# Softmax reciprocals of a two-layer graph-attention kernel turned as 16 columns and spread over the partitions through DRAM

### What does this kernel compute?

```python
# layer 0, x: (16, 512, 256), adj: (16, 512, 512)
h = einsum('bni,oi->bno', x, W_fc); f1, f2 = h @ a1, h @ a2
scores = leaky_relu(f1[:, :, None] + f2[:, None, :], 0.2)
attn = softmax(where(adj == 0, -1e9, scores), axis=2)
x = layernorm(x + elu(attn @ x))
# layer 1, 8 heads of 32
q, k, v = x @ Wq.T, x @ Wk.T, x @ Wv.T            # each (b, n, 8, 32)
scores = where(adj != 0, einsum('bqhd,bkhd->bhqk', q, k) / sqrt(32), -inf)
c = einsum('bhqk,bkhd->bqhd', softmax(scores), v).reshape(b, n, 256)
gate = sigmoid(concat([c, x]) @ Wg.T + bg)
out = layernorm(x + gate * x + (1 - gate) * c)
```

### Which lines change?

- The reciprocals of one half (4 heads, 4 query tiles: 16 columns of 128 queries) were spread by VectorE to 128 x 512 (`s_wide`), turned by four transposes and copied by ScalarE from PSUM to `recip_b` (128 x 512). Now the 16 columns themselves are turned by one transpose to 16 x 128, ScalarE copies those, a transfer sends them to a DRAM tensor (8 KB), and a second transfer reads each head's row of 512 back into its 32 partitions of `recip_b` (256 KB). `normalise` waits for that transfer. The last half of the last graph keeps the old way.
- Nearly all places in the timetable are new, as are the `misc` banks, and the waits for banks follow them. VectorE still makes 9 of the 32 copies of turned probabilities of a graph, but other ones.
- `y_out` shares the memory of `th`, so `tanh` waits for the store of the graph before.
- First graph: its third and fourth tiles behind the aggregation are worked singly, the fillers that TensorE runs in gaps (`keep_going`) are fewer (14, 18, 24 become 5, 16, 14), all packing of q and k is issued by SyncE, the first weights are loaded on SyncE, the identity matrix comes behind the first adjacency, and the second graph's features ahead of it.

```diff
-AT_LOAD_X = (-324,)
-AT_LOAD_ADJ = (-221,)
-AT_PACK = (-22, -16, -10, -4, 31, 38, 50, 44)
-AT_STORE = (286,)
...
-AT_TURN_RECIP = (102, 155)
...
-IDENT_IN, WEIGHTS_IN = -323, -220
-FIRST, LAST = -324, 286
-BY_VECTOR = (1, 2, 4, 6, 9, 16, 19, 20, 26)
...
+AT_LOAD_X = (-319,)
+AT_LOAD_ADJ = (-188,)
+AT_PACK = (-15, -9, -3, 3, 33, 15, 9, 21)
+AT_STORE = (298,)
...
+AT_TURN_RECIP = (95, 150)
...
+AT_SEND_RECIP = (106, 160)
+AT_SPREAD_RECIP = (112, 168)
+AT_NORMALISE = (116, 175)
...
+AT_RECIP = (84, 139)
...
+AT_COPY_RECIP = (99, 149)
...
+WEIGHTS_IN = -187
+FIRST, LAST = -319, 298
+BY_VECTOR = (0, 1, 4, 6, 7, 8, 11, 14, 16)
...
-BANK_Z = (0, 2, 1, 1)
-BANK_AGG = (0, 2)
-BANK_V = (0, 2)
-BANK_ROWS = (0, 2)
-BANK_GATE = (1, 2)
-BANK_X1 = (0, 1)
-BANK_QK = (0, 2, 2, 0)
-BANK_Y = (2, 1)
+BANK_Z = (2, 1, 0, 1)
+BANK_AGG = (2, 0)
+BANK_V = (2, 0)
+BANK_ROWS = (0, 0)
+BANK_GATE = (1, 0)
+BANK_X1 = (2, 1)
+BANK_QK = (2, 1, 0, 2)
+BANK_Y = (0, 1)
...
+SECOND_LOAD_ADJ = (-230,)
...
@@ -182,9 +186,10 @@
         recip_b = sb("recip_b", [P, N])
         c_t = sb("c_t", [P, 2, N])
         th = sb("th", [P, KT, N])
+
+        y_out = th[:].rearrange("p k (t i) -> p (k t) i", t=2)
         diff = sb("diff", [P, KT, N])
         summ = sb("summ", [P, KT, N])
-        y_out = sb("y_out", [P, NT, H])
         w_hi = sb("w_hi", [P, 4, KT, H], F32R)
         w_lo = sb("w_lo", [P, 4, KT, H], F32R)
         w_gc = sb("w_gc", [P, KT, H])
@@ -207,6 +212,8 @@
         s_val = sb("s_val", [P, NH, NT])
         s_rec = sb("s_rec", [P, NH, NT])
         s_wide = sb("s_wide", [P, NT, HPH, DK])
+        rec_t = sb("rec_t", [HPH * NT, 2, P])
+        rec_d = nc.dram_tensor("rec_d", (2, HPH, NT, P), F32, kind="Internal").ap()
         stats = sb("stats", [P, 2, NT, 6])
         mean_var = sb("mean_var", [P, 2, NT, 2])
         var_eps = sb("var_eps", [P, 2, NT])
...
+        def agg_bank(g, t):
+            return misc[BANK_Z[3]] if g == 0 and t == 3 else misc[BANK_AGG[t // 2]]
...
-            return (misc[BANK_ROWS[0]], ps_s[1])[oh]
-
-        def by_scalar(g, h, part):
-            return g == 0 and h < 2 and part >= 2
+            return (misc[LAST_GATE_BANK], ps_s[1])[oh]
 
         @block.sync
         def _(sp):
+            sp.dma_start(fc_in, w_fc).then_inc(consts_in, 16)
+            sp.dma_start(attn_in[:], w_attn).then_inc(consts_in, 16)
+
             def load_x(g):
                 wait(sp, res_done, 2 * (g - 1))
                 src = x[bass.ds(g, 1)].rearrange("g (t p) i -> p (g t) i", p=P)
@@ -343,26 +360,36 @@
 
                 wait(sp, s_mm, U * (g - 1) + (2 * half + 1) * Q + 2 * j + 2)
                 for part in range(PARTS):
-                    if not by_scalar(g, h, part):
-                        sp.dma_start(*pack_ends(h, part)).then_inc(packed[h], 16)
+                    sp.dma_start(*pack_ends(h, part)).then_inc(packed[h], 16)
...
+            def send_recip(g, half):
+                sp.wait_ge(rec_copied, 2 * g + half + 1)
+                wait(sp, rec_in, 16 * (2 * g + half))
+                sp.dma_start(rec_d[half].rearrange("j t q -> (j t) q"), rec_t[:, half]).then_inc(rec_out, 16)
+
+            def spread_recip(g, half):
+                sp.wait_ge(rec_out, 16 * (2 * g + half + 1))
+                wait(sp, c_done, 2 * g + half)
+                sp.dma_start(recip_b[:], rec_d[half].rearrange("j t q -> j (t q)").unsqueeze(1)
+                             .to_broadcast([HPH, DK, N])).then_inc(rec_in, 16)
...
-                for g, n in due(AT_LOAD_ADJ, tick, B):
+                for g, n in due(AT_LOAD_ADJ, tick, B, [(1, SECOND_LOAD_ADJ)]):
                     load_adj(g)
-                if tick == IDENT_IN:
+                if tick == WEIGHTS_IN - 1:
                     sp.dma_start(ident[:], eye).then_inc(ident_in, 16)
                 if tick == WEIGHTS_IN:
...
-            keep_going(14)
+            keep_going(5)
...
-                    keep_going(18)
+                    keep_going(16)
 
             def turn_recip(g, half):
-                pe.wait_ge(rec_wide, 2 * g + half + 1)
+                if (g, half) == (B - 1, 1):
+                    pe.wait_ge(rec_wide, 1)
+                else:
+                    pe.wait_ge(rec_done, 2 * g + half + 1)
                 if g == B - 1 and half == 1:
                     pe.wait_ge(s_exp, U * g + U - 1)
                 else:
                     if half == 0:
-                        if g + 1 < B:
-                            wait(pe, qk_lo, 4 * (g + 1) + 1)
-                        else:
-                            wait(pe, v_done, 2 * g + 1)
-                    if half == 1:
-                        if g + 2 < B:
-                            wait(pe, z_copied, 4 * (g + 2) + 2)
+                        if g >= 1:
+                            wait(pe, tanh_done, 2 * (g - 1) + 2)
                         else:
                             if g + 1 < B:
-                                wait(pe, v_done, 2 * (g + 1) + 2)
+                                wait(pe, h_done, 4 * (g + 1) + 4)
                             else:
+                                wait(pe, v_done, 2 * g + 2)
+                    if half == 1:
+                        if g + 1 < B:
+                            wait(pe, v_done, 2 * (g + 1) + 2)
+                        else:
+                            if g >= 1:
                                 wait(pe, applied, 4 * (g - 1) + 2)
-                for qt in range(NT):
-                    last = turn(rows_bank(g, half)[:, qt * P:qt * P + P],
-                                s_wide[:, qt].rearrange("p j d -> p (j d)"), ident[:])
-                last.then_inc(rec_rows, 1)
+                            else:
+                                wait(pe, rec_copied, 2 * g + 1)
+                if (g, half) == (B - 1, 1):
+                    for qt in range(NT):
+                        last = turn(rows_bank(g, half)[:, qt * P:qt * P + P],
+                                    s_wide[:, qt].rearrange("p j d -> p (j d)"), ident[:])
+                    last.then_inc(rec_rows, 1)
+                else:
+                    rec = s_rec[:, half * HPH:half * HPH + HPH].rearrange("p j t -> p (j t)")
+                    turn(misc[BANK_ROWS[half]][0:HPH * NT, 0:P], rec, ident[:]).then_inc(rec_rows, 1)
 
             def project_v(g, t):
...
@@ -511,22 +557,24 @@
                 if n == 0:
                     wait(pe, z_copied, 4 * g + 1)
                 if n == 4:
-                    if g >= 2:
-                        wait(pe, rec_copied, 2 * (g - 2) + 2)
-                    else:
-                        wait(pe, z_copied, 4 * g + 2)
+                    wait(pe, z_copied, 4 * g + 3)
                 for mt in (2 * part, 2 * part + 1):
-                    last = mm(misc[BANK_AGG[t // 2]][:, t % 2 * H:t % 2 * H + H], z_t[:, mt, t * P:t * P + P],
+                    last = mm(agg_bank(g, t)[:, t % 2 * H:t % 2 * H + H], z_t[:, mt, t * P:t * P + P],
                               x_in[:, g % 2, mt], start=(mt == 0), stop=(mt == NT - 1))
                 if t % 2 == 1 and part == 1:
                     last.then_inc(agg_done, 1)
+                if g == 0 and t == 2 and part == 1:
+                    last.then_inc(tile_agg, 1)
...
@@ -703,7 +751,10 @@
 
             def normalise(g, half):
                 dve.wait_ge(c_mm, 4 * g + 2 * half + 2)
-                dve.wait_ge(rec_copied, 2 * g + half + 1)
+                if (g, half) == (B - 1, 1):
+                    dve.wait_ge(rec_copied, 2 * B)
+                else:
+                    dve.wait_ge(rec_in, 16 * (2 * g + half + 1))
                 wait(dve, gate_mm, 2 * g)
                 wait(dve, ds_done, 2 * g)
                 vec.tensor_tensor(c_t[:, half], ps_c[:], recip_b[:], ALU.mult).then_inc(c_done, 1)
@@ -775,11 +826,30 @@
                 vec.tensor_tensor(s_val[:, hs], s_sum[:, hs],
                                   valid[:, g % 4].unsqueeze(1).to_broadcast([P, HPH, NT]), ALU.mult).then_inc(sum_valid, 1)
                 dve.wait_ge(sum_valid, 2 * g + half + 1)
+                wait(dve, rec_rows, 2 * (g - 1) + half + 1)
                 vec.reciprocal(s_rec[:, hs], s_val[:, hs]).then_inc(rec_done, 1)
-                dve.wait_ge(rec_done, 2 * g + half + 1)
-                wait(dve, rec_rows, 2 * g + half)
-                vec.tensor_copy(s_wide[:], s_rec[:, hs].rearrange("p j t -> p t j").unsqueeze(3)
-                                .to_broadcast([P, NT, HPH, DK])).then_inc(rec_wide, 1)
+                if (g, half) == (B - 1, 1):
+                    dve.wait_ge(rec_done, 2 * B)
+                    vec.tensor_copy(s_wide[:], s_rec[:, hs].rearrange("p j t -> p t j").unsqueeze(3)
+                                    .to_broadcast([P, NT, HPH, DK])).then_inc(rec_wide, 1)
+
+            def first_back():
+                dve.wait_ge(tile_e, 1)
+                vec.scalar_tensor_tensor(hx[:, 2], hx[:, 2], 0.0, x_in[:, 0, 2], ALU.max, ALU.add).then_inc(tile_res, 1)
```

(172 more changed lines are left out.)

33 lines of the change are left out of this document (3 added, 30 removed).

### What did one profiled run look like?

One profiled execution on the slowest core, in us unless ns is written; L12 is line 12 of the kernel. 1 busy time (PEld: TensorE's weight loads), 2 busy tenths in 40 slices (PEclk: granted clock), 3 DMA queues, 4 the chain that ended last, 5 costly groups with the idle time before them and its releaser, 6 DMA issues. The chain is left out here.

```text
span 971.4 us, 21661 instructions
## 1 busy us (share of the span) xinstructions
PE 940.7 (97%) x7044; PEld 728.7 (75%) x7044; DVE 865.2 (89%) x2369; ACT 786.5 (81%) x1904; POOL 281.9 (29%) x308
## 2 busy tenths in 40 slices
PE   7799999999999999999999999999999999999996
PEld 6686877778787787877778787777878778787664
DVE  6699899899999989999998999989999998988864
ACT  2288888978888798888879888897888879888783
POOL 2212042232313323241242315223231432322112
PEclk9999999999999999999999999999999999999999
DMA  5272703636244363524536342463624436341511
GB/s 188 58 182 71 170 23 89 173 88 154 63 113 108 88 174 88 130 63 110 134 89 174 70 124 69 100 162 88 159 60 115 103 88 153 88 109 39 135 25 44
DMA packets 64077, 103.48 MB, mean 107 GB/s; under 512 B 9280, under 2 KB 27104, under 8 KB 63968
## 3 DMA queue, kind: packets, MB, share of 16 engines
q1 hardware_dynamic: 63616, 101.55, 41.9%
q10 hardware_dynamic: 352, 0.56, 0.3%
HBM read 26.58 MB, written 8.39 MB: 36 GB/s over the span
## 5 line engine op out<-in xcount | busy, mean ns | idle before, releaser
L923 ACT ACTIVATE probs<-ps_s,s_min 128x512 f32<-128x512 f32 x512 | 359.5, 702 | 117.0 <-DVE s_min L701 104.4
L701 DVE CUSTOM_DVE_ANT_0 ps_s<-ps_s,mask_add 128x512 f32<-128x512 f32 x512 | 354.0, 695 | 63.1 <-PE ps_s L405 60.9
L416 PE MATMUL ps_t<-ident,probs 128*128 128x128 f32 x2048 | 310.5, 274 | 2.3 <-DVE probs_t L691 0.5
L416 PEld LDWEIGHTS ps_t<-ident,probs 128*128 128x128 f32 x2048 | 247.9, 141 | 84.3 <-issue 37.1
L405 PE MATMUL ps_s<-qk_pack 128*128 128x512 f32 x512 | 255.0, 498 | 4.5 <-ACT probs L923 2.3
L914 ACT COPY probs_t<-ps_t 128x512 f32<-128x512 f32 x368 | 219.6, 597 | 0.3 <-PE ps_t L416 0.3
L405 PEld LDWEIGHTS ps_s<-qk_pack 128*128 128x128 f32 x512 | 96.7, 189 | 49.7 <-ACT probs L923 22.6
L519 PE MATMUL misc<-x_in,z_t 128*128 128x256 f32 x512 | 126.1, 380 | 1.3 <-ACT z_t L943 1.3
L431 PE MATMUL ps_c<-probs_t,v 128*32 128x256 f32 x2048 | 124.2, 382 | 0.0
L1072 POOL TENSOR_TENSOR diff<-x_t,c_t 128x1024 f32<-128x1024 f32 x15 | 35.7, 2380 | 250.2 <-DVE c_t L709 250.2
L923 ACT ACTIVATION_READ_ACCUMULATOR probs<-ps_s,s_min 128x1 f32 x512 | 107.1, 209 | 0.0
(11 more groups left out here) (98 smaller groups left out, 1420.3 us busy)
## 6 DMA issues: line engine op xcount, KB each, us to landing
qk_pack<-stage SPq DMA_DIRECT2D x508, 128.0 KB, 2.8
adj_in<-adj SPq DMA_DIRECT2D x16, 1024.0 KB, 7.1
x_in<-x SPq DMA_DIRECT2D x16, 512.0 KB, 4.0
out<-y_out SPq DMA_DIRECT2D x15, 512.0 KB, 3.1
qk_pack<-stage ACTq DMA_DIRECT2D x4, 128.0 KB, 3.4
out<-y_out SPq DMA_DIRECT2D x2, 256.0 KB, 2.3
probs_t<-wq_t SPq DMA_DIRECT2D x1, 256.0 KB, 6.6
probs_t<-wk_t SPq DMA_DIRECT2D x1, 256.0 KB, 6.8
```

The lines of the kernel that those rows point to most:

```text
L416: last = turn(ps_t[u % 2][:, kt * P:kt * P + P], probs[:, u % 2, kt * P:kt * P + P], ident[:])
L701: vec.tensor_tensor_reduce(ps_s[u % 2][:], ps_s[u % 2][:], mask_add[:, g % 2, qt], -SCALE, BIG, ALU.add, ALU.min, s_min[:, u:u + 1]).then_ ...
L923: fun(probs[:, u % 2], ps_s[u % 2][:], ACT.Exp, bias=s_min[:, u:u + 1], scale=-1.0, accum_out=s_sum[:, h, qt:qt + 1]).then_inc(s_exp, 1)
```

### How fast was the old version?

| what | value |
|---|---|
| time, median of 3 (lowest to highest) | 974.87 us (974.04 to 975.05) |
| the profiled execution's own time | 973.16 us |
| span of the profile, 21661 instructions | 971.4 us |
| TensorE busy | 940.7 us, 97% |
| VectorE busy | 865.2 us, 89% |
| ScalarE busy | 786.5 us, 81% |
| GpSimd busy | 281.9 us, 29% |
| mean granted TensorE clock | 0.996 |
| data moved by DMA | 103.48 MB, mean 107 GB/s |

### What was expected?

The prediction took TensorE to bound the kernel: 974.9 us less 14.0 us for the transposes and 1.5 us at the start gives 959.4 us, range 954.5 to 965 us, with 0.93 for faster.

### Faster or slower?

The kernel now needs 2.3% more time.

The changed kernel takes 996.37 us (median of 4, 994.76 to 999.42) beside 974.45 us before: a ratio of 1.0232, 95% interval 1.0219 to 1.0244. It is 2.3% slower, where 959.4 us was forecast.

What follows compares the result with a forecast made beforehand.

Steps and rivals of the forecast that it cites:

- TensorE bounds the kernel, and 93 transposes less are 14.0 us: Steady stretch: TensorE busy 297.93 of 300 us; dropping 93 reciprocal transposes at 0.150 us each takes 14.0 us off it.
- The two transfers fit into the 7.5 us between the copy and the normalise: First halves: two transfers of 2.3 to 3 us, 4.6 to 6 us together, land before VectorE's normalise, little to spare.
- 17 ticks: First half, copy of the turned rows to normalise: at 0.445 us a tick, a gap of 7.5 us.
- a late spread: First halves: spread about 1.0 us late in each of 16, 16 us come back, 975.4 us; slower overall had 0.04.
- The start gains 1.5 us: First graph: tile-wise work wins 1 to 2 us of TensorE's idle time at the start, taken as 1.5 us.

### Why was the prediction wrong?

**The main cause.** The transfer that spreads the reciprocals over the partitions (256 KB, outermost dimension the four heads) runs on 4 of the 16 DMA engines. In the first half of a graph's heads it lands 7.4 us (median) after its issue, in the second half 5.9 us. VectorE stood before the normalise, the multiplication that needs it, for 28.2 us and 6.1 us, and the scores behind it with it. In the two halves with nothing issued behind it the transfer landed after 4.6 and 4.7 us and VectorE did not wait; the 7.4 us are those of a transfer on four engines with the packing of q and k issued behind it. With the same bytes sent as four transfers of 32 rows, one for each head, each on 16 engines, they landed in 3.3 us and the kernel took 964.90 us in place of 996.37 us. Sent as two transfers of two heads, both on the same 2 engines, they landed after 10.6 us and it took 1080.8 us. So 31.5 us hang on how many engines carry 256 KB. The time adds up as 974.5 us before, 3.7 us for the new timetable, banks and first graph, 13.3 us less for the reciprocals' new way, and 31.5 us for the few engines: 996.4 us.

The Trainium skill (DMA: Bandwidth & Descriptors, "Why a DMA increments its semaphore by 16 and not by 1" and "Rules for kernel authors") says that the slowest dimension above 1 of each of the two access patterns sets the number of engines, the largest number up to 16 that divides both, and that an outermost dimension under 16 confines a transfer to at most that many; for a transfer issued from SyncE or ScalarE the engines left out are counted on the semaphore at once. The traces agree: outermost 4 gave 4 engine landings and one early record, 2 gave 2, and 32 gave 16.

**TensorE bounds the kernel, and 93 transposes less are 14.0 us.** Right in direction and near in size, partly by luck. With the old transposes, copies and no transfers, all else as changed, the kernel took 978.20 us; with the new way in four transfers 964.90 us. That is 13.3 us, and a graph takes 56.47 us in place of 57.39 us. But TensorE's busy time fell by only 7.8 us (936.4 to 928.6 us) and its idle time by 5.5 us, where the forecast put all of it at the transposes and nothing at waits. Its waits for ScalarE's copies out of `ps_t` fell by 2.5 us, so the copies taken off ScalarE and VectorE may have been worth something in themselves; this was not tested apart. In the changed kernel the gain was hidden: TensorE had less to do and waited instead.

**The two transfers fit into the 7.5 us between the copy and the normalise.** This is the step that failed. The forecast took 2.3 to 3 us for each of the two, 4.6 to 6 us together, after the 2.3 us that the store of `y_out` takes for 256 KB. Bytes alone don't price a transfer: by shape the spread is 4 x 32 rows. The first transfer was fine, 1.3 us for 8 KB. The second took 7.4 us, so both together needed 8.7 us. The time to be had, counted as 17 ticks, was short as well: with the normalise not waiting, 6.8 us lie between the copy and the normalise in first halves, and 9.8 us in second where 11.5 us were counted. The forecast did name a late spread as the way in which the time would end on the other side, with a lateness of 1.0 us and 975.4 us; the lateness was 1.8 us for each first half on the average (28.2 us over 16), second halves waited too (6.1 us), and few engines as the reason were not in it.

**What no term had.** A transfer on few engines also holds up what is queued behind it. With the normalise taking its factors from a constant buffer and not waiting at all, the kernel still took 976.24 us (one run), 11.3 us over the one with four transfers. TensorE waited for packed q and k for 9.4 us there and for 1.2 us with four transfers. In the changed kernel the first head packed behind a spread had landed 8.0 us after its first issue, with four transfers 4.3 us; the output's store behind the spread took 6.8 us in place of 3.1 us. So of the 31.5 us some 20.1 us are the wait itself, and the rest comes with the transfer's load on four engines; that packing is all of that rest was not shown.

**The start gains 1.5 us.** Wrong in sign. The first exponential of the scores started 2.1 us later than before, and the end behind the last one was 1.3 us longer. The old way of turning the reciprocals in the new timetable took 978.20 us beside 974.50 us, so timetable, banks, shared `y_out` and the first graph's new order together cost 3.7 us. None of it is in the graphs of the middle (57.39 us beside 57.41 us): in the profiled executions it was 1.8 us at the start, 1.9 us in the last graph's exponentials and 1.3 us behind the last one. More filler matmuls at the start kept the clock up and moved nothing (995.31 us); the old places of the identity's and the second graph's loads made it 4.1 us slower. What holds the start back was not found.

### What carries over to other kernels?

Price a transfer by its shape as well as its bytes: read the outermost dimension of both sides, and if it is a small number, such as the number of heads here, count on only that many DMA engines (4 gave 4 and 2 gave 2). Split such a transfer so that each part has many rows outermost, as the four parts of 32 rows here, even if this means more issues. Look also at what is issued right behind a transfer on few engines: it makes that transfer later and becomes late itself. In a trace, a low flat DMA share at a flat rate (here 2 tenths at about 100 GB/s) and fewer landing records than 16 give it away, and a wait put down to "issue" in front of an operation that reads a transferred buffer is worth checking against the landings.

### What did the runs show of the hardware?

- Undisturbed, the 4 engines moved about 100 GB/s together, in packets of 2 KB that took 84 ns each; 32 x 84 ns are 2.7 us for one engine's share of the spread. With nothing issued behind it the spread landed after 4.6 and 4.7 us, with 7 to 11 packing transfers issued behind it before it had landed after 6.5 to 8.0 us.
- A small store to DRAM landed in 1.3 us (8 KB, 31 of 31 between 1.3 and 1.4 us).
- The granted clock can fall in the middle of the kernel as well. In the kernel with two transfers of two heads, where TensorE stood for up to 6.4 us at a time behind the normalise, it fell to its lower level (1.2 GHz) 14 times between 100 and 1060 us. In the changed kernel, where this wait was at most 1.7 us, it stayed at its upper level (2.4 GHz) from 45 to 946 us.
